# Zero fills with fewer, longer pieces, a look-up moved and a bias scaled earlier in a two-layer transformer kernel

### Which function is being tuned?

```python
# layer 0, experts
gate = sum(one_hot(topi, 16) * topv[..., None], axis=-2)       # top 2 of a softmax
h = relu(einsum('bsd,edh->bseh', tensor, W1) + b1)             # hidden 512
y = einsum('bseh,ehm->bsem', h, W2) + b2
out = einsum('bse,bsem->bsm', gate, y)
# layer 1, experts and shared experts
a = silu(einsum('td,edh->teh', xf, w1) + b1) * (einsum('td,edh->teh', xf, w3) + b3)   # hidden 176
y = einsum('teh,ehd,te->td', a, w2, cw) + cw @ b2
z = silu(xf @ sw1 + sb1) * (xf @ sw3 + sb3) @ sw2 + sb2
# after each feed-forward part
x = x + gb * ffn(h)
```

### Which lines change?

The source of a fill becomes 16 partitions of eight rows each in place of 128 partitions of one row; the spare rows shrink from 15 tiles to one for each layer, and the table's entries are cut off at `DUMMY`, so that all unused slots read that tile. On TensorE in layer 1 the look-up goes from the end of a turn of the pipeline to behind the hidden product. VectorE scales `b2B` by the output gate behind `shared_add(0)` in place of ahead of the slots.

```diff
-    SPARE = SLOTS - TOPK * T // P
     DUMMY = E * REGION
-    ROWS = DUMMY + SPARE * P
+    ROWS = DUMMY + P
...
-        zeros = sb("zeros", [P, RW])
+        ZR = 8
+        zeros = sb("zeros", [P // ZR, ZR * RW])
...
                 for i in range(8):
-                    eng.dma_start(xs[l][bass.ds(n[i] + (a + i) * REGION, P), :], zeros[:, :]).then_inc(z_sent, 16)
+                    eng.dma_start(xs[l][bass.ds(n[i] + (a + i) * REGION, P), :].rearrange("(p k) w -> p (k w)", k=ZR),
+                                  zeros[:, :]).then_inc(z_sent, 16)
...
-                sp.dma_start(xs[l][DUMMY:ROWS, :].rearrange("(k p) d -> p k d", p=P),
-                             zeros[:, :].unsqueeze(1).to_broadcast([P, SPARE, RW])).then_inc(z_sent, 16)
+                sp.dma_start(xs[l][DUMMY:ROWS, :].rearrange("(p k) w -> p (k w)", k=ZR), zeros[:, :]).then_inc(z_sent, 16)
...
-            pool.memset(zeros[:, D:D + 1].bitcast(I32), NOWHERE)
+            pool.memset(zeros[:, :].rearrange("p (k w) -> p k w", k=ZR)[:, :, D:D + 1].bitcast(I32), NOWHERE)
...
-                dve.tensor_copy(tbl[:, :], value_row).then_inc(t_ready, 1)
+                dve.tensor_scalar(tbl[:, :], value_row, float(DUMMY), None, ALU.min).then_inc(t_ready, 1)
...
             shared_add(0)
+            dve.wait_ge(ld_w1, 96 * E)
+            link(dve.tensor_tensor(b2B[:, :].rearrange("p (e d) -> p e d", e=E), b2B[:, :].rearrange("p (e d) -> p e d", e=E),
+                                   gB[:, 1, 1, :].unsqueeze(1).to_broadcast([P, E, D]), ALU.mult))
             shared_gate(2)
...
-            dve.wait_ge(ld_w1, 96 * E)
-            link(dve.tensor_tensor(b2B[:, :].rearrange("p (e d) -> p e d", e=E), b2B[:, :].rearrange("p (e d) -> p e d", e=E),
-                                   gB[:, 1, 1, :].unsqueeze(1).to_broadcast([P, E, D]), ALU.mult))
             run_slots(dve, SLOTS, NX, [(1, biased), (2, gated), (0, None), (5, result1)], experts)
...
-            run_slots(pe, SLOTS, NX, [(1, slot_hidden1), (0, slot_turn(1)), (3, slot_turn_act),
-                                      (4, slot_out1), (0, None)], experts)
+            run_slots(pe, SLOTS, NX, [(1, slot_hidden1), (0, None), (0, slot_turn(1)), (3, slot_turn_act),
+                                      (4, slot_out1)], experts)
```

### What does the profiler show before the change?

How to read it: one execution, slowest core, us unless ns; L and a number is a source line. 1 busy time by engine, 2 the same in 40 slices (tenths; PEclk the granted TensorE clock), 3 DMA queues, 4 the chain that set the end, 5 groups by cost and what they waited for, 6 DMA issues and landing times.

```text
span 559.7 us, 11091 instructions
## 1 busy us (share of the span) xinstructions
PE 429.6 (77%) x2525; PEld 317.5 (57%) x2525; DVE 365.9 (65%) x1229; ACT 267.6 (48%) x713; POOL 250.2 (45%) x322
## 2 busy tenths in 40 slices
PE   4896742298998992799889889896568978999850
PEld 3664641198998991365564555564424546777630
DVE  6876654054665663599999999999453444556436
ACT  3254531053554550676876776774332125555430
POOL 3105357033444454245457657546565004556550
PEclk9998765598999996899999999999589979899985
DMA  9942122556666774833213400000011211222107
GB/s 250 275 87 60 36 57 82 156 143 184 185 183 183 237 256 114 207 70 93 57 38 88 118 2 20 21 2 19 21 61 54 49 29 44 60 77 76 48 4 225
DMA packets 65904, 55.53 MB, mean 99 GB/s; under 512 B 9676, under 2 KB 55293, under 8 KB 65714
## 3 DMA queue, kind: packets, MB, share of 16 engines
q1 hardware_dynamic: 58914, 44.83, 31.0%
q0 software_dynamic: 5056, 8.48, 4.4%
q10 hardware_dynamic: 1872, 1.52, 0.9%
HBM read 41.15 MB, written 15.60 MB: 101 GB/s over the span
## 4 chain that ended last, share of the span: by engine, by line
PE 36%; DVE 30%; issue 14%; DMA 6%; SPq 5%; another core or an unknown queue 4%; ACT 3%; POOL 1%; DVEq 0%; POOLq 0%; ACTq 0%
PE bank L1559 7%; PE bank L1552 5%; PE bank L1567 5%; PE bank L1645 4%; DVE qk_sums L1248 4%; PE bank L1707 3%; DVE work L1241 3%; DVE big L1241 3%; DVE work L1285 3%; PE bank L1599 2%; DVE ln_stats L261 2%; PE bank L1544 2%; SPq L603 2%; PE bank L1699 2%
## 5 line engine op out<-in xcount | busy, mean ns | idle before, releaser
L756 POOL DMA_INDIRECT results<-work x94 | 91.7, 975 | 140.6 <-issue 51.1
L1599 PE MATMUL bank<-late,work 128*128 128x512 f32 x192 | 93.7, 616 | 2.6 <-ACT work L910 2.4
L888 ACT ACTIVATE work<-bank,mcol 128x128 f32<-128x128 f32 x94 | 43.0, 457 | 85.8 <-PE bank L1544 73.1
L1552 PE MATMUL bank<-work,big 128*128 128x128 f32 x376 | 52.4, 285 | 0.0
L1599 PEld LDWEIGHTS bank<-late,work 128*128 128x128 f32 x192 | 33.8, 195 | 30.8 <-issue 26.8
L1195 DVE TENSOR_SCALAR work<-bank,b_columns 128x128 f32<-128x128 f32 x94 | 28.7, 346 | 33.4 <-PE bank L1552 26.4
L1567 PE MATMUL bank<-big,work 128*128 x376 | 50.2, 277 | 0.1
L1202 DVE TENSOR_TENSOR work<-bank,bias_big 128x352 f32<-128x352 f32 x47 | 24.6, 524 | 38.2 <-PE bank L1559 29.1
L747 POOL DMA_INDIRECT sorted_tokens<-late,router_at x32 | 31.2, 974 | 39.4 <-DVE late L1144 17.6
L1552 PEld LDWEIGHTS bank<-work,big 128*128 128x128 f32 x376 | 48.2, 201 | 0.3 <-ACT work L888 0.3
L1559 PE MATMUL bank<-big,work 128*128 x94 | 42.1, 531 | 6.7 <-ACT work L888 6.7
(11 more groups left out here) (227 smaller groups left out, 1001.0 us busy)
## 6 DMA issues: line engine op xcount, KB each, us to landing
big<-in_W SPq DMA_DIRECT2D x47, 256.0 KB
work<-sorted_tokens SPq DMA_DIRECT2D x94, 65.0 KB
big<-in_w SPq DMA_DIRECT2D x48, 88.0 KB
big<-results SPq DMA_DIRECT2D x16, 256.0 KB, 2.9
sorted_tokens<-zeros SPq DMA_DIRECT2D x2, 975.0 KB
sorted_tokens<-zeros SPq DMA_DIRECT2D x24, 65.0 KB
late<-in_WqkvbT SPq DMA_DIRECT2D x1, 1544.0 KB
results<-work POOLq DMA_INDIRECT x94
```

What stands on the lines that cost most here:

```text
L756: pool.indirect_dma_start(ys[l], bass.IndirectOffsetOnAxis(xg[b][:, D:D + 1].bitcast(I32), 0), yo[b], None, bounds_check=TOPK * T - 1, oob ...
L888: act.activation(xgT[b % 2], bank[:, ends[b % 2], 0:P], ACT.Identity, bias=scale_shift[0], scale=scale_shift[1]).then_inc(e_xTc, 1)
L1552: last = pe.matmul(hidden_half(b, c), w1r[t % NW][:, c * P:(c + 1) * P], xgT[b % 2], start=True, stop=True)
L1599: last = pe.matmul(bank[:, 2 * k + i, :], h3T[b], Wqkvb[:, k * HD + i * 512:k * HD + (i + 1) * 512], start=True, stop=True)
```

### How fast was the old version?

| what | value |
|---|---|
| time before, median of 3 (lowest to highest) | 558.78 us (556.42 to 563.19) |
| profiled execution: own time; span | 561.41 us; 559.7 us |
| busy TensorE; VectorE; ScalarE; GpSimd | 429.6; 365.9; 267.6; 250.2 us |
| 95 to 110 us, layer 0's table and fills: TensorE busy, DMA share | 2.32 of 15 us, 0.61 |
| 110 to 197 us, layer 0's slots: TensorE busy | 80.71 of 87 us |
| 420 to 452.6 us, layer 1's shared experts: TensorE, VectorE busy | 28.00, 12.79 of 32.6 us |
| 463 to 530 us, layer 1's slots: TensorE busy, granted clock | 64.86 of 67 us, 0.97 |
| `zeros` to the spare rows (L567): issue | 2 transfers of 975 KB, in 16.87 us from 7.81 us |
| scaling of `b2B` (L1366) | 2.28 us from 452.46 us |

### What happened to the run time?

The edit cost 0.83% of the run time.

| | kernel before | with the change |
|---|---|---|
| median of 42 runs | 559.46 us | 563.94 us |
| lowest to highest | 555.6 to 563.99 us | 559.86 to 568.8 us |
| ratio, 95% interval | 1 | 1.0083, 1.0066 to 1.0100 |
| profiled execution: own time; span | 561.41; 559.7 us | 563.28; 561.6 us |

The change makes the kernel 0.8% slower, clear of the noise; within 2% it counts as no change.

A forecast was written before the change was run, and what follows sets the result against it. The only reachable TensorE wait was taken to be the start of layer 0's expert tiles, set by SyncE's queue. 558.8 - 2.5 (fills) + 0.3 (scaling) = 556.6 us, look-up neutral; range 552 to 562.

The forecast's parts named there:

- priced the pair at 0.3 us: Layer 1, look-up and scaling moved: look-up neutral, scaling costs about 0.3 us.
- neutral: Layer 1's slots: the 0.30 us look-up, moved, runs under 0.69 us of the hidden product's streaming and costs nothing.
- The strongest way to the other side: Layer 1's slots: look-up delays the transpose 0.30 us in 47 slots, 14.1 us, about 570.7 us; slower by over 2%: 0.05.
- The scaling was sized rightly: Shared experts: the moved scaling of b2B (2.28 us) holds back the third group's gates, costing about 0.3 us.
- The fills' 2.5 us: Start of layer 0's expert tiles: expert loads about 2.0 us earlier, some 0.5 us less waiting, 2.5 us off the path.
- the 0.5 us that the prediction meant to save: Layer 0, last expert load's issue to first tile's: some 0.5 us of 1.2 us goes, part read as zero rows landing.
- rightly taken as free: Fewer spare rows at the start lie under other work and give nothing.

### Why was the prediction wrong?

Forecast were 556.6 us and a range of 552 to 562; measured were 563.94, against 559.46 before.

**The main cause is the pair of small moves on TensorE and VectorE; the fills, forecast to gain, gained nothing.** With TensorE's look-up of a slot's expert number and VectorE's scaling of `b2B` moved and nothing else, the kernel took 565.24 us against 561.48, ratio 1.0083 (1.0053 to 1.0113), the same ratio as the whole change. With the fills' transfers made cheap and the rest of the change as it is, it was as slow, 1.0098 (1.0064 to 1.0133). Each move alone gave 1.0019 and 1.0029, both within the noise. The prediction had priced the pair at 0.3 us: this term of its sum was far too small. How much of the loss is the pair's is less sure: the whole change with only its fills put back, on another chip, gave 1.0039 (1.0004 to 1.0074), which is 0.4% for the same two moves.

**The look-up was not neutral.** The prediction looked at the steady loop of layer 1's slots, and in the turn that was read it was right: the look-up, 0.30 us, still runs beside other work, and the transpose starts 0.69 us after the hidden product began, as before. It missed the first turn, where no product stands ahead. In the kernel before the first transpose started 0.04 us after the shared experts' last addition had ended; with the look-up in front it is 0.50 us, in every kernel that has it there. The strongest way to the other side that the prediction named, all 47 turns late by the whole look-up, 14.1 us, didn't occur.

**The scaling was sized rightly where it now stands.** It holds back the shared experts' third group by 0.30 us (15.71 us from first to last addition, 15.41 before), as forecast. In its old place it cost nothing that the chain of waits showed, so there was nothing to gain.

**These two places make 0.76 us. With the two moves alone the kernel lost 3.8 us by the medians, so 3.0 us of that are not located.** The traces put the rest nowhere fixed: layer 1's slots, from the first transpose to the last product, took 86.7 to 91.9 us in the kernels with both moves and 87.0 to 89.3 in those with neither, with the clock granted to TensorE between 0.91 and 0.96. In five traces that clock was 0.92, and there they took 89.27 and 89.34 us with neither move, 89.30 with the look-up moved, 89.40 and 89.44 with both. But at 0.94 they took 89.05 us with the scaling moved and 87.47 in the kernel before, so single traces don't settle it. Over the whole span of all timed runs the granted clock averaged 0.893 to 0.896 in the five kernels with both moves and 0.896 to 0.898 in those with neither: a lower clock goes with the moves, but which of the two brings the other is not shown.

**The fills' 2.5 us were not there.** The step that failed is that layer 0's zero fills, in fewer and longer pieces, are issued and land sooner, and that TensorE's first token tile follows. SyncE's eight fills took 10.29 us to issue in place of 6.83, and TensorE's first transpose came at 110.49 us in place of 109.67. Three things were wrong in it.

First, 16 neighbouring partitions are a slow source. Between 94 and 104 us the DMA engines were 0.96 busy and moved 117 GB/s, where before they were 0.52 busy and moved 134. By the Trainium skill (SBUF — State Buffer, Door 1: The DMA port swizzle), partitions 0 to 15 reach 4 of the 16 ports of SBUF, with 104 GB/s measured for a transfer of 1 MiB. This trace agrees, with 117 GB/s, scatters included, at full engines. With the same 16 pieces taken from partitions 8 apart, ScalarE's eight fills needed 13.5% of the DMA engines between 91 and 104 us and not 38.9%.

Second, the issue didn't shorten with that: it took 9.64 us, and 10.07 us with the old 128 pieces where it began early. In all traces it ended 4 to 7 us after GpSimd's last scatter had ended, whenever it began, so an earlier start of the fills was given back.

Third, the end of the issue doesn't set the tile loads by itself. With the spare rows cut and the old fills kept, the issue happened to end 2.07 us earlier than before and the expert loads to start 2.07 us earlier, and the tile loads were still asked for at 107.23 us (107.01 before): SyncE waited 2.6 us for the rows to land. In the kernel before the same wait took at most 0.35 us, less than the 0.5 us that the prediction meant to save.

**What the fills cost in the end is small and open.** Alone, with the one spare tile, they gave 1.0052 (1.0020 to 1.0084) from neighbouring partitions and 1.0019 (0.9995 to 1.0044) from 32 partitions 4 apart. So the neighbouring ones cost something; the two traces that have them show the first transpose at 110.41 and 110.49 us, and the other nine at 108.52 to 110.02. How that adds to the price of the pair is not settled: with the fills the two moves gave 1.0083, without them 1.0083 on one chip and 1.0039 on another. The spare rows alone gave 1.0004: rightly taken as free.

### What carries over to other kernels?

Read the first turn of a loop apart from its steady turns: what a queue hides in the loop stands bare behind the wait that opens it. Before a transfer is cut into fewer pieces, ask from which partitions of SBUF they come, and whether the engine behind them waits for their issue or for their landing. A sum of 2 or 3 us out of 560 needs the trace of more than one execution, since here equal slots differed by 5 us.

### What was not expected of the hardware?

- With 128 pieces a fill, SyncE's eight took 6.6 to 7.7 us to issue where they began with one or two scatters of GpSimd left to issue, and 10.07 us where four were left. That the scatters slow the issue is only read from these starts and ends; it wasn't tried apart.
- A fill of the same bytes in the same number of packets took almost three times the DMA time from partitions 0 to 15 (38.9% of the engines) as from partitions 8 apart (13.5%), and those were a little cheaper than 128 short pieces (15.5%).
- Two moves that gave 1.0019 and 1.0029 alone gave 1.0083 together. Their sum is 1.0048, and the upper ends of the two intervals, 1.0049 and 1.0058, leave room for 1.0083 without more, and with the one spare tile the same two moves gave 1.0039 on another chip, so it isn't shown that they strengthen each other.
